# Ternary down chunks made inside the last up pass, and residual rows completed by accumulating DMAs

## The diff under test

Rounds and signs of chunks 0 to 7 stand in steps 53 to 60 of the loop. The chunk loads move from the hardware queue of SyncE to the queue of GpSimd, with four buffers instead of three from chunk 8 on. The attention rows are added to the residual rows by accumulating DMAs from memory (`y_add`) and no longer by GpSimd's tensor_tensor. The first down quarter goes tile by tile, with tile 6 transposed before tile 4 and tile 7 before tile 6. The up operand xq is stored pass by pass, so that fp8 chunks 0 to 11 can take the place of the passes that are done.

```diff
-        wds = [at(o, D) for o in (49152, 57344, 114688)]
-        w8d = [at(o, D, F8) for o in
-               [122880 + 2048 * i for i in range(4)] +
-               [65536 + 2048 * i for i in range(12)]]
-        meanb = at(90112, D)
-        ys = [at(o, D) for o in [131072 + 8192 * t for t in range(4)] +
-              [163840 + 8192 * t for t in range(4)]]
+        wds = [at(o, D) for o in (49152, 57344, 114688, 122880)]
+        w8d = [at(65536 + 2048 * i, D, F8) for i in range(16)]
+        ys = [at(o, D) for o in (172032, 180224, 188416, 131072, 139264,
+                                 147456, 155648, 163840)]
...
+        def wd_slot(i):
+            return i % 2 if i < 8 else (i - 6) % 4
...
+            for t in range(NT):
+                if t == 0:
                     sp.wait_ge(p_f.sem, p_f["h", 7, 7])
+                    sp.wait_ge(v_f.sem, v_f["s1", 7, 7])
+                elif t == 3:
+                    sp.wait_ge(a_f.sem, a_f["qa", 6])
+                elif t == 5:
                     sp.wait_ge(a_f.sem, a_f["qa", 7])
...
-            gp.wait_ge(d_bl.sem, d_bl["all"])
-            gp.wait_ge(d_mb.sem, d_mb["all"])
+            def dn_load(i):
+                b = wd_slot(i)
+                if i < 2:
+                    gp.wait_ge(a_w.sem, a_w["abs", 1, 30 + i])
+                elif i == 8:
+                    gp.wait_ge(a_f.sem, a_f["qa", 5])
+                elif i != 9:
+                    gp.wait_ge(a_w.sem, a_w["sgn", 1, i - 2 if i < 8
+                                            else i - 4])
+                d_wd[b].dma(gp.dma_start(out=wds[b][:, :], in_=wdn_d[i]), i)
+
+            def y_add(t):
+                if t == 0:
+                    gp.wait_ge(d_bp.sem, d_bp["all"])
+                gp.wait_ge(d_yl[t].sem, d_yl[t][t])
+                src = band_park if t == 0 else \
+                    AP(band_park.tensor, band_park.offset + (NQ - 1) * D,
+                       [[0, 128], [1, D]])
+                d_ya[t].dma(gp.dma_start(out=ys[t][:, :], in_=src,
+                                         accum_op=AX.add), t)
+
+            for i in range(12):
+                dn_load(i)
             for t in range(NT):
-                gp.wait_ge(d_yl[t].sem, d_yl[t][t])
-                g_y.up(gp.tensor_tensor(ys[t][:, :], ys[t][:, :],
-                                        (meanb if t else bandl)[:, :],
-                                        AX.add), ("add", t))
+                y_add(t)
+            for i in range(12, 32):
+                dn_load(i)
...
             for q in range(4):
-                if q == 0:
-                    for t in range(4):
-                        claim(t)
-                        te.wait_ge(a_f.sem, a_f["hq", t, 3])
-                    for k in range(8):
-                        for t in range(4):
-                            down(0, t, k, k == 7)
...
-                for t in range(4, 8):
-                    if q == 0 and t == 6:
+                for t in range(NT):
+                    if q == 0 and t in (4, 6):
                         p = p_f
                         for k in range(4):
-                            flip2(7, k)
+                            flip2(6 + (t - 4) // 2, k)
                         p = p_y
...
-                if m in (54, 56):
-                    wround(1, (m - 54) // 2)
-            for t in (6, 7):
-                for k in range(11):
-                    piece(t, k)
-                    if t == 6 and k in (1, 3, 5, 7, 8, 9):
-                        wround(1, 2 + (1, 3, 5, 7, 8, 9).index(k))
...
+                if 53 <= m < 61:
+                    wround(1, m - 53)
...
+            for t in (6, 7):
+                for k in range(11):
+                    piece(t, k)
...
             nxt = 8
             for q in range(4):
-                for half in range(2):
-                    for t in range(4 * half, 4 * half + 4):
-                        if nxt < 32:
-                            wround(1, nxt)
-                            nxt += 1
-                        evict(q, t)
...
+                for t in range(NT):
+                    if nxt < 32:
+                        wround(1, nxt)
+                        nxt += 1
+                    evict(q, t)
...
-                    if j == 0:
-                        se.wait_ge(a_f.sem, a_f["qa", 5])
-                    if j == 4:
-                        se.wait_ge(p_f.sem, p_f["up", NPR - 1])
+                    out, src = w8d[j % 16], wds[wd_slot(j)]
+                    if j in (0, 4, 8, 12):
+                        se.wait_ge(p_f.sem, p_f["up", 4 * j + 15])
...
                 for s in abs_at.get(m, ()):
                     wabsum(1, s)
-            for j in range(6):
-                wsign(1, j)
+                if 53 <= m < 61:
+                    wsign(1, m - 53)
             quant2(6)
-            for j in range(6, 8):
-                wsign(1, j)
```

More of the change, by code:

```diff
@@ L277, in build_program @@
         hq = [at(o, DF, BF16) for o in hq_off]
-        wds = [at(o, D) for o in (49152, 57344, 114688)]
-        w8d = [at(o, D, F8) for o in
-               [122880 + 2048 * i for i in range(4)] +
-               [65536 + 2048 * i for i in range(12)]]
-        meanb = at(90112, D)
-        ys = [at(o, D) for o in [131072 + 8192 * t for t in range(4)] +
-              [163840 + 8192 * t for t in range(4)]]
-        bandl = ys[7]
-        dump2 = [at(196608 + 1024 * i, 512, BF16) for i in range(2)]
+        wds = [at(o, D) for o in (49152, 57344, 114688, 122880)]
+        w8d = [at(65536 + 2048 * i, D, F8) for i in range(16)]
+        ys = [at(o, D) for o in (172032, 180224, 188416, 131072, 139264,
+                                 147456, 155648, 163840)]
+        dump2 = [at(R6 + 1024 + 1024 * i, 512, BF16) for i in range(2)]
         d_c, d_q, d_bo, d_pk = sig("d_c"), sig("d_q"), sig("d_bo"), sig("d_pk")
@@ L298, in build_program @@
         d_up = [sig(f"d_up{i}") for i in range(12)]
-        d_wd = [sig(f"d_wd{i}") for i in range(3)]
+        d_wd = [sig(f"d_wd{i}") for i in range(4)]
         d_wa = [sig(f"d_wa{i}") for i in range(2)]
-        d_bp, d_mb, d_bl = sig("d_bp"), sig("d_mb"), sig("d_bl")
+        d_bp = sig("d_bp")
+        d_ya = [sig(f"d_ya{i}") for i in range(8)]
         d_yl = [sig(f"d_yl{i}") for i in range(8)]
@@ L440, in sync_prog @@
                     out=upsb[up_slot(n)][:, :], in_=wup_park[n % 32]), n)
[L441 to L458, removed]
+            for t in range(NT):
+                if t == 0:
                     sp.wait_ge(p_f.sem, p_f["h", 7, 7])
+                    sp.wait_ge(v_f.sem, v_f["s1", 7, 7])
+                elif t == 3:
+                    sp.wait_ge(a_f.sem, a_f["qa", 6])
+                elif t == 5:
                     sp.wait_ge(a_f.sem, a_f["qa", 7])
-                    sp.wait_ge(v_f.sem, v_f["q", 7])
-                elif t == 7:
-                    sp.wait_ge(g_y.sem, g_y["add", 0])
                 d_yl[t].dma(sp.dma_start(
                     out=ys[t][:, :], in_=x_own[t * 128:(t + 1) * 128, :]), t)
[L467 to L487, removed]
             for t in range(NT):
@@ L821, in up_pair @@
                             ups[up_slot(n)][:, cc * 128:(cc + 1) * 128],
-                            xq[:, cc * T + q * 256:cc * T + (q + 1) * 256],
+                            xq[:, q * T * 4 + cc * 256:
+                               q * T * 4 + (cc + 1) * 256],
                             start=(cc == 0), stop=(cc == NCH - 1))
@@ L1074, in wround @@
                 else:
-                    s = j % 3
+                    s = wd_slot(j)
                     buf = wds[s]
-                    ve.wait_ge(d_wd[s].sem, d_wd[s]["q", j])
+                    ve.wait_ge(d_wd[s].sem, d_wd[s][j])
                 v_w.up(ve.tensor_scalar(
@@ L1344, in evict @@
                 if q == 0:
-                    ve.wait_ge(g_y.sem, g_y["add", t])
+                    ve.wait_ge(d_ya[t].sem, d_ya[t][t])
                 ve.wait_ge(p_y.sem, p_y["dn", q, t])
-                v.up(ve.scalar_tensor_tensor(
+                v_y.up(ve.scalar_tensor_tensor(
                     ys[t][:, cc], pb[t][:, :], o2s[:, t:t + 1], ys[t][:, cc],
@@ L1377, in final @@
                      ("y", t))
+            for t in (6, 7):
+                for k in range(11):
+                    piece(t, k)
+            ve.wait_ge(v.sem, v.n)
+            v.up(ve.tensor_scalar(o2s[:, :], o2s[:, :], wscale[:, 1:2], None,
+                                  AX.mult))
+            ve.wait_ge(v.sem, v.n)
+            v = v_y
             nxt = 8
             for q in range(4):
-                for half in range(2):
-                    for t in range(4 * half, 4 * half + 4):
-                        if nxt < 32:
-                            wround(1, nxt)
-                            nxt += 1
-                        evict(q, t)
-                        if q == 3:
-                            if t >= 1:
-                                final(t - 1)
```

(15 more changed lines are left out.)

## What the kernel has to compute

```python
def weight_quant(w):
    scale = jnp.clip(jnp.mean(jnp.abs(w)), EPS, None)
    return jnp.clip(jnp.round(w / scale), -1.0, 1.0) * scale
def hbitlinear(x, w, bits):
    return jnp.einsum('bsd,fd->bsf', act_quant(fwht(x), bits), weight_quant(w))
...
h = jnp.square(jax.nn.relu(hbitlinear(hidden_states, w_up, ACT_BITS)))
return hbitlinear(h, w_down, ACT_BITS)
...
x = _layernorm(x + attention(x))
x = _layernorm(x + ffn(x))
```

## Baseline

| | |
|---|---|
| time, median of 3 runs | 1416.88 us (1416.07 to 1477.9) |
| the profiled execution, its own time | 1423.47 us |
| its span, slowest core (all cores 1397.5 to 1421.9) | 1421.9 us |
| TensorE matmuls busy (PE) | 1089.8 us, 77% |
| VectorE busy (DVE) | 572.9 us, 40% |
| ScalarE busy (ACT) | 573.4 us, 40% |
| GpSimd busy (POOL) | 429.0 us, 30% |

### Its profile

The page is one execution under the profiler, slowest core; times in us unless marked ns, Lnnn a source line. Parts: engine busy times, 40 slices in busy tenths (PEclk is TensorE's granted clock), DMA queues, the critical chain, the costliest instruction groups (busy, mean ns, idle before and its releaser), DMA issues.

```text
span 1421.9 us, 18654 instructions; the slowest of 8 cores (1397.5 to 1421.9 us)
## 1 busy us (share of the span) xinstructions
PE 1089.8 (77%) x6529; PEld 726.0 (51%) x6529; DVE 572.9 (40%) x826; ACT 573.4 (40%) x752; POOL 429.0 (30%) x240
## 2 busy tenths in 40 slices
PE   1766777686647767889355789999999977699996
PEld 0223677676637753334133556777777733244442
DVE  0003000303000012583766556786767887432234
ACT  0000331022413225520357675777863455654421
POOL 4887878888831000000411111001100002700000
PEclk9999889999957888999777789999999998789998
DMA  9999999999959997896059777888863265864214
GB/s 292 332 336 329 330 333 298 277 311 262 298 191 313 325 304 255 266 303 228 1 192 297 264 280 237 287 279 272 281 207 117 75 237 197 304 210 148 89 60 178
DMA packets 62192, 348.20 MB, mean 245 GB/s; under 512 B 7453, under 2 KB 7837, under 8 KB 26141
## 3 DMA queue, kind: packets, MB, share of 16 engines
q1 hardware_dynamic: 40965, 203.86, 44.0%
q0 software_dynamic: 21136, 143.14, 30.6%
HBM read 329.67 MB, written 17.83 MB: 244 GB/s over the span
## 4 chain that ended last, share of the span: by engine, by line
PE 35%; DMA 26%; POOL 12%; ACT 9%; DVE 9%; issue 8%; DVEq 0%; ACTq 0%; POOLq 0%; SPq 0%
DMA mem<-x_full 14%; PE pb L880 13%; POOL mem L510 12%; PE pb L819 8%; DMA mem<-wv 5%; PE pb L836 4%; PE pb L717 4%; ACT mem L1476 3%; DMA mem<-wdn 3%; PE pb L729 2%; PE pb L696 2%; DMA mem<-wup 2%; DVE mem L1078 2%; DMA mem<-wo 2%; DMA mem<-xo_t 1%
## 5 line engine op out<-in xcount | busy, mean ns | idle before, releaser
L510 POOL TENSOR_TENSOR mem<-mem 128x2048 f32<-128x2048 f32 x63 | 284.1, 4510 | 48.4 <-DMA mem<-x_full 47.5
L819 PE MATMUL pb<-mem 128*128 128x256 bf16 x2048 | 244.1, 279 | 15.6 <-ACT mem L1476 13.2
L880 PE MATMUL pb<-mem 128*128 128x512 fp8e4 x1024 | 230.3, 387 | 27.3 <-ACT mem L1476 26.7
L819 PEld LDWEIGHTS pb<-mem 128*128 128x128 fp8e4 x2048 | 202.9, 100 | 57.0 <-issue 22.2
L880 PEld LDWEIGHTS pb<-mem 128*128 128x128 bf16 x1024 | 100.8, 99 | 155.6 <-issue 41.1
L1476 ACT ACTIVATE mem<-mem 128x2048 fp8e4<-128x2048 f32 x64 | 126.0, 1993 | 62.8 <-DVE mem L1078 62.8
L1456 ACT ACTIVATE mem<-mem 128x2048 f32<-128x2048 f32 x60 | 114.3, 1906 | 86.5 <-DMA mem<-wup 66.1
L836 PE MATMUL pb<-mem 128*128 128x512 bf16 x512 | 125.3, 389 | 11.3 <-DVE mem L1240 11.3
L565 PE MATMUL pb<-mem 128*104 128x512 f32 x128 | 67.0, 674 | 62.7 <-DMA mem<-wq 62.7
L1078 DVE TENSOR_SCALAR mem<-mem 128x2048 f32<-128x2048 f32 x64 | 85.1, 1348 | 27.1 <-DMA mem<-wdn 21.6
L696 PE MATMUL pb<-mem 128*128 128x104 f32 x512 | 72.7, 312 | 27.0 <-DMA mem<-wv 25.8
(11 more groups left out here) (149 smaller groups left out, 1249.3 us busy)
## 6 DMA issues: line engine op xcount, KB each, us to landing
mem<-x_full POOLq DMA_DIRECT2D x64, 1024.0 KB, 12.9
mem<-wup POOLq DMA_DIRECT2D x32, 1024.0 KB, 13.0
mem<-wdn POOLq DMA_DIRECT2D x32, 1024.0 KB, 7.5
mem<-wdn SPq DMA_DIRECT2D x32, 1024.0 KB, 6.7
mem<-wup SPq DMA_DIRECT2D x28, 1024.0 KB, 9.2
mem<-wup_park SPq DMA_DIRECT2D x96, 256.0 KB, 5.5
mem<-wq SPq DMA_DIRECT2D x16, 1024.0 KB, 14.9
mem<-wk_t SPq DMA_DIRECT2D x16, 1024.0 KB, 14.8
```

The costliest lines, as they stand in the source:

```text
L510: g_x.up(gp.tensor_tensor(acc[:, :], acc[:, :], xsl[i][:, :], AX.add), ("x", j))
L819: mm = te.matmul(pb[b][:, i * 256:(i + 1) * 256], ups[up_slot(n)][:, cc * 128:(cc + 1) * 128], xq[:, cc * T + q * 256:cc * T + (q + 1) * 256],
L880: mm = te.matmul(pb[t][:, :], hq[t][:, fc * 128:(fc + 1) * 128], w8d[i % 16][:, j * 512:(j + 1) * 512], start=(fc == 0), stop=(fc == NFCH ...
```

## On the chip

Slower: a run takes 0.99% more time than it did.

The change made the kernel about one per cent slower: 1430.92 us median (1430.15 to 1431.62) against 1417.24 us, a ratio of 1.0099 with a 95% interval of 1.0079 to 1.0119. The profiled execution took 1430.29 us; its span is 1428.8 us on the slowest core, where the kernel before showed 1421.9 us.

The account below looks back on a forecast made before the run. TensorE's waits for Signs of down chunks (26.7 us) limited the stretch, about 30 us winnable at most. The loop loses about 26 us, the gapless start moves about +5 us and a little more: 1422 us, range 1402 to 1440.

Parts of the forecast that it names:

- The loop: Up pass four, steps 53 to 60: each step a Relu-to-Relu cycle, 70 us instead of about 44, losing about 26 us.
- The way to the other side: In the loop, VectorE and ScalarE overlap across steps: loss only 5 us, kernel about 1402 us; no separate chance given.
- Behind the loop: First down quarter: limited by TensorE, about 64 us with transposes, but chunk 15 late; gapless start near 1251 us, not 1246.
- 8 times 3.4 us: Behind the loop: Signs 8 to 15 follow the last integer eviction and alternate with moments, 3.4 us each.
- The first half: First down quarter, after the change: limited by TensorE, about 64 us with its transposes.
- a little more for chunk loads queued behind the accumulating DMAs: Behind the loop: chunk loads waiting in the queue after the adds, a small unsized addition to about +5 us.
- The sum: Whole kernel: later start of the gapless down matmuls, about +5 us and a little more, giving 1422 us.
- the forecast start: Start of the gapless down matmuls: near 1251 us instead of 1246 us.

## Looking back

### Why the prediction was right in direction and too small in size

**The loop: right, to half a microsecond.** The prediction read from the rows that each loop step would become a cycle, Relu to Relu, of 8.0 us, or 10.3 and 9.8 us where the pieces are longer, 70 us in all, with a loss of 26 us. Measured: 69.8 us for steps 53 to 60 on every core where the kernel before took 44.3, a loss of 25.5 us. This is the main cause of the slower kernel. ScalarE runs its queue in order; the Sign at the end of a step waits for the round that VectorE makes last in that step (4.13 us idle in step 53), and the next Relu, on which VectorE's next step hangs, stands behind the Sign. With the same Signs issued one step later, right behind the next Relu, and nothing else moved, the eight steps took 50.1 us and the kernel 0.9982 of the time before instead of 1.0099.

**The way to the other side: it did not come.** The prediction allowed that VectorE and ScalarE might overlap across steps, with a loss of only 5 us and a time of 1402 us. They did not in this order of issue; the overlap came only when the Sign was moved, and then the loss was 5.8 us (50.1 - 44.3). Even so that kernel took 0.9982 of the time before, about 1415 us, because only 9.0 us came back behind the loop where that way needed 20.

**Behind the loop: right in kind, a term mis-sized.** Of the down matmuls 740 run without a gap up to the end. The prediction let this gapless stretch start 5 us later than before, and so 20 or 21 us of the loop's loss come back: the first quarter limited by TensorE, and chunk 15 late by "8 times 3.4 us" of Signs alternating with moments. The first half held: up to 1225 us TensorE was busy 23 to 24 of 25 us. The term that was mis-sized is the 27.2 us for the eight Signs: from the start of the Sign of chunk 8 to the end of that of chunk 15 (1212.63 to 1252.47 us) 39.8 us were measured. Chunks 8 to 11 and chunks 12 to 15 ran at ScalarE's pace, 3.1 us each, but between them ScalarE idled for 15.9 us, because the load of chunk 12 came 15.8 us after its issue on DMA engines that were 97 to 102% busy. TensorE waited 13.6 us in one piece, only 14.0 us of the loop's loss came back, and the start moved by 11.5 us, counted from step 53 and averaged over the cores. The prediction's "a little more for chunk loads queued behind the accumulating DMAs" named the place but not the mechanism: with those loads issued between the adds the kernel stayed at 1.0092, as chunk 15 came no earlier. Most of it is the traffic of the adds: with them cut to 128 of 2048 columns, the attention rows left out of the rest, the gapless stretch started 8.0 us sooner, the ratio fell to 1.0011, and TensorE's longest wait fell to 4.5 us.

**The sum.** 25.5 us paid in the loop, 4.9 us back before the first down matmul (most of it because TensorE had run ahead in the slowed loop, so that the Relus of steps 61 and 62 came 1.26 us apart where the kernel before had 5.22) and 9.1 us behind it give 11.5 us, where the prediction had about 5. The rest of the 13.7 us between the medians is not explained by these traces; the time at which a core enters step 53 differs between the cores by 23 us in the profile before and by 19 us in the one after. So it is luck that the forecast start, near 1251 us, lies so close to the 1252.6 us of the slowest core: that core had entered step 53 at 1076.9 us, 5.2 us earlier than the slowest core of the kernel before. Two readings of the prediction were off without moving its sum: the steps of the kernel before took 5.0 to 7.4 us and not 5.2 to 6 (their total of 44 is right), and the change takes six rounds out of the way of the last quantizations and not eight, since two already stood in the loop.

**What the early chunks are worth.** The prediction did not ask whether the early Signs pay at all. They do: with the early rounds and Signs put back where the kernel before had them, and the rest of the change kept, the loop took 44.3 us and yet the kernel 1.0205 of the time before, since tile by tile nothing can end before chunk 7 (TensorE waited 46.6 us for Signs, where with the change it waited 17.4). From the Relu of step 61 to the gapless start that kernel needed 41.4 us more, against the 25.5 us that the loop pays. The change made the first quarter depend on early chunks and then bought them with a wait in every step. Two parts of the change stay unpriced: no run put the chunk loads back on SyncE's queue or the adds back on GpSimd.

### What to carry to other kernels

Before work is placed into a loop's idle time, follow the order of issue on its engine around one step: if it waits for something that another engine makes late in the same step, and the next step's first link stands behind it, the step's length becomes the sum of the links, however idle both engines look. Issue it one step later, behind the link that the next step needs; here that brought the gapless stretch 14.6 us forward. And where adds are moved from a compute engine to the transfers, count the bytes in the stretch where they land: here 7.5 of the 8 MB of adds cost 8.0 us, in a stretch in which the DMA engines had to feed the weights.

### What was not expected of the hardware

The DMA engines moved fewer bytes per busy time with accumulating transfers among them: 256 to 286 GB/s at a share of 0.97 to 1.02, where chunk loads with hardly any adds ran at 350 GB/s and a share of 0.99. The residual rows that share the stretch do not explain it: with the adds cut to 128 columns, 1175 to 1225 us still held those rows and moved 159 and 136 GB/s at shares of 0.47 and 0.42, which by proportion, an estimate, is 338 and 324 GB/s for a full share. The Trainium skill says of reductions between cores, in "Collectives: The Full Stack", section "The bandwidth ceiling: the fold count and why AG ≠ RS ≠ AR", that an add in the transfer costs a second source read and not the arithmetic. The lower rate here fits that, but no run here shows the second read itself.

TensorE's granted clock followed its work: with the early chunks put back behind the loop it was 0.53 and 0.50 of full speed, close to the lower of the two levels (1.2 of 2.4 GHz), in the 50 us in which TensorE was busy for 12 us, and 0.95 in the next 25, in which it was busy for 24.17.
